# Norms applied on ScalarE, four token buffers, whole FFN products and a new instruction order in an eight-core audio tower

## The edit

The token weights get a buffer and a transfer of their own, ahead of the rest of that pack; the tensors `tok_act` grow from two buffers to four. The application of both norms goes from VectorE to ScalarE, as one activation with a bias that GpSimd makes. The experts are ranked by one comparison matrix summed along both axes, in place of two comparisons. The FFN product `inner` and its two halves are made for all 508 columns at once, except in the last tile. The calls of all engines and the PSUM banks are ordered anew, with other numbers of `hold_clock` matmuls.

```diff
-        tok_params = sb("tok_params", [128, 3 * D + 1 + EYE])
+        w_tok = sb("w_tok", [128, 2 * D])
+        tok_params = sb("tok_params", [128, D + 1 + EYE])
...
-        tok_act = sb("tok_act", [128, 2, 2, DZ])
+        tok_act = sb("tok_act", [128, RT, 2, DZ])          # RT = 4
...
+        def parts(n):
+            if n < NE * NG - 1:
+                return (slice(0, GW),)
+            return (slice(0, HALF), slice(HALF, GW))
...
+            load_token_weights()
             load_params()
...
             # pool
+            def norm_shift(k, n):
+                pool.wait_ge(s[("rstd1", "rstd2")[k]], n + 1)
+                pool.tensor_scalar(shift[:, k, n:n + 1], mv[:, k, n, 0:1], rstd[:, k, n:n + 1], -1.0,
+                                   ALU.mult, ALU.mult).then_inc(s[("shift1", "shift2")[k]], 1)
...
             def inner_los(n):
-                for m in range(2):
-                    pool.wait_ge(s["inner_hi_done"], 2 * n + m + 1)
+                for m, part in enumerate(parts(n)):
+                    pool.wait_ge(s["inner_hi_done"], n + m + 1)
...
             # act
             def tanh(n):
-                if n >= 2:
-                    act.wait_ge(s["score_done"], n - 1)
+                if n >= RT:
+                    act.wait_ge(s["score_done"], n - RT + 1)
...
+            def norm_apply(k, n):
+                act.wait_ge(s[("shift1", "shift2")[k]], n + 1)
+                if n >= 2:
+                    act.wait_ge(s[("z1_done", "z2_done")[k]], n - 1)
+                act.activation((xn1, xn2)[k][:, n % 2, :], res[:, n, :], ACT.Identity, bias=shift[:, k, n:n + 1],
+                               scale=rstd[:, k, n:n + 1]).then_inc(s[("xn1", "xn2")[k]], 1)
...
             def inner_his(n):
-                for m in range(2):
-                    act.wait_ge(s["inner_done"], 2 * n + m + 1)
+                for m, part in enumerate(parts(n)):
+                    act.wait_ge(s["inner_done"], n + m + 1)
...
             # dve
-            def norm_apply(k, n):
-                dve.wait_ge(s[("rstd1", "rstd2")[k]], n + 1)
-                if n >= 2:
-                    dve.wait_ge(s[("z1_done", "z2_done")[k]], n - 1)
-                dve.tensor_scalar((xn1, xn2)[k][:, n % 2, :], res[:, n, :], mv[:, k, n, 0:1],
-                                  rstd[:, k, n:n + 1], ALU.subtract, ALU.mult).then_inc(s[("xn1", "xn2")[k]], 1)
...
             def inners(n):
                 if n >= 2:
-                    dve.wait_ge(s["inner_lo_done"], 2 * (n - 1))
-                for m in range(2):
-                    part = slice(m * HALF, (m + 1) * HALF)
+                    dve.wait_ge(s["inner_lo_done"], n - 1)
+                for part in parts(n):
                     dve.scalar_tensor_tensor(inner[:, half_, part], h_bank(n, 1)[:, part], inner_scale[:],
                                              silu[:, half_, part], ALU.mult, ALU.mult).then_inc(s["inner_done"], 1)
...
-                count_above(rank_, masked_, h, E)
+                then(dve.tensor_tensor(not_below, other, own, ALU.is_ge))
+                then(dve.tensor_tensor(places[:, h, :, :, 0:E], not_below, before, ALU.mult))
...
+                then(dve.tensor_reduce(rank_, places[:, h, :, :, 0:E + 1], AX.X, ALU.add))
+                then(dve.tensor_reduce(losses, places[:, h, :, :, 0:E].rearrange("p b i j -> p b j i"), AX.X, ALU.add))
+                then(dve.tensor_tensor(rank_, rank_, losses, ALU.subtract))
...
             # pe: token_layer(0, 0)
-                        pe.wait_ge(s["tok_params"], 16)
+                        pe.wait_ge(s["tok_weights"], 16)
...
             # pe: down(n)
-                    if b % 2 == 0:
-                        pe.wait_ge(s["inner_lo_done"], 2 * n + 1 + b // 2)
+                    if b == 0:
+                        pe.wait_ge(s["inner_lo_done"], n + 1)
+                    if b == 2 and len(parts(n)) == 2:
+                        pe.wait_ge(s["inner_lo_done"], n + 2)
...
             # pe: the list
-            hold_clock(4, 2)
+            hold_clock(5, 2)
             window_scores(0)
-            hold_clock(2, 2)
+            hold_clock(3, 2)
             window_scores(1)
-            hold_clock(7, 2)
+            hold_clock(8, 2)
...
-            hold_clock(1, 6, ("max_done", 24))
...
-            hold_clock(4, 0, ("silu_done", 3))
...
+            queries(2, 7, ("att_done", 5))
+            hold_clock(3, 1, ("max_done", 20))
+            max_scores(0, 7, ("maxT_copied", 7))
...
+            hold_clock(2, 1, ("max_done", 20))
...
+            hold_clock(3, 1, ("max_done", 20))
+            weighted(6, ("exp_done", 21))
...
+            hold_clock(3, 1, ("max_done", 20))
+            rows(2, ("inner_done", 1), ("silu_done", 2))
...
-            hold_clock(4, 6, ("acc_done", 14))
+            hold_clock(1, 5, ("acc_done", 13))
```

More of the change, by code:

```diff
@@ L40 @@
 RING = 3
+RT = 4
+ON_PE = 8
 THIRDS = (6, 3, 0)
@@ L50 @@
 BANK = {
[L51 to L64, removed]
[4 rows of a table removed]
+    "tok": (0, 1, 2, 0, 4, 2, 0, 7),
+    "pooled": (0, 3, 3, 3, 0, 3, 0, 3),
+    "h": (0, 3, 3, 5, 1, 0, 6, 3),
+    "z1T": (1, 5, 2, 3, 5, 5, 5, 7),
+    "lat": (5, 4, 4, 3, 4, 4, 4, 2),
+    "maxT": (6, 3, 4, 6, 7, 7, 4, 7),
+    "val": (1, 7, 2, 1, 3, 1, 2, 5),
+    "q": (5, 1, 7, 4, 0, 4, 0, 4, 1, 3, 0, 5, 5, 5, 2, 2, 0, 4, 7, 4, 6, 2, 5, 6),
+    "max": (3, 6, 5, 3, 1, 6, 6, 5, 4, 2, 2, 0, 1, 7, 5, 7, 2, 0, 7, 1, 4, 4, 7, 2),
+    "s": (3, 6, 6, 5, 4, 3, 6, 3, 0, 4, 7, 5, 6, 5, 0, 3, 6, 5, 4, 6, 2, 5, 6, 2),
+    "ctx": (6, 3, 6, 5, 0, 0, 2, 6),
+    "att": (0, 0, 3, 6, 6, 0, 7, 7),
+    "z2T": (7, 5, 5, 4, 4, 2, 3, 7),
+    "gate": (4, 7, 5, 4, 6, 2, 5, 6),
[4 rows of a table added]
     "amax": (1,),
@@ L565, in mark_lower, with mark_places @@
                     pool.memset(lower[:, i, 0:i], 1.0).then_inc(s["lower_set"], 1)
+            def mark_places():
+                for i in range(E):
+                    ins = pool.memset(places[:, :, :, i, E:E + 1].rearrange("p g b c -> p (g b) c"), float(E - 1 - i))
+                ins.then_inc(s["places_set"], 1)
+            mark_places()
             mark_lower()
@@ L622, in _ @@
+            join_band(7)
+            first_lo(6)
+            latent_copy(6)
+            residual(0)
+            norm_eps(0, 7)
+            norm_rstd(0, 7)
+            norm_shift(0, 7)
+            norm_eps(1, 0)
             residual(1)
-            first_lo(6)
-            latent_copy(5)
-            norm_eps(0, 7)
+            first_lo(7)
+            norm_rstd(1, 0)
+            norm_shift(1, 0)
+            second_lo(0)
             norm_eps(1, 1)
-            norm_rstd(0, 7)
+            residual(2)
@@ L653, in _ @@
+            inner_los(1)
             residual(7)
-            second_lo(5)
+            norm_rstd(1, 6)
             inner_los(2)
+            add_pair(0)
+            norm_shift(1, 6)
             inner_los(3)
-            norm_eps(1, 6)
+            second_lo(6)
             norm_eps(1, 7)
-            norm_rstd(1, 6)
             norm_rstd(1, 7)
-            second_lo(6)
+            add_pair(1)
+            norm_shift(1, 7)
+            add_pair(2)
+            inner_los(4)
             second_lo(7)
-            inner_los(4)
@@ L664, in _ @@
-            add_pair(2)
             inner_los(5)
@@ L889, in _ @@
             high_halves()
-            copy_h(1)
+            copy_z1T(0)
             tanh(4)
-            copy_z1T(0)
+            tanh(5)
+            norm_apply(0, 1)
             window_exp(3)
+            first_hi(1)
             copy_pooledT(2)
@@ L905, in _ @@
             query_hi(2, 0)
+            copy_z1T(1)
             window_exp(4)
+            window_exp(5)
+            norm_apply(0, 2)
+            first_hi(2)
             latent_low_rows(1)
@@ new lines, in _ @@
+            first_hi(3)
+            exps(0, 0)
+            copy_z1T(3)
+            copy_h(4)
+            exps(1, 0)
+            copy_maxT(1)
+            copy_h(5)
+            exps(2, 0)
+            latent_low_rows(3)
+            latent_again(3)
+            norm_apply(0, 4)
+            latent_high_rows(3)
+            first_hi(4)
+            copy_pooledT(6)
+            copy_ctxT(0)
+            query_hi(0, 3)
+            exps(0, 1)
+            exps(1, 1)
+            norm_apply(0, 5)
@@ L983, in _ @@
             exps(1, 3)
             exps(2, 3)
-            copy_z1T(7)
-            copy_z2T(1)
+            copy_maxT(4)
+            latent_low_rows(6)
+            copy_h(7)
+            latent_again(6)
+            copy_maxT(5)
+            latent_high_rows(6)
+            copy_ctxT(2)
+            query_hi(0, 6)
+            query_hi(1, 6)
+            query_hi(2, 6)
             copy_ctxT(3)
-            copy_maxT(5)
+            norm_apply(0, 7)
+            first_hi(7)
             exps(0, 4)
@@ L991, in _ @@
             exps(2, 4)
-            latent_low_rows(6)
+            exps(0, 5)
+            norm_apply(1, 0)
+            exps(1, 5)
```

(243 more changed lines are left out.)

722 lines of the change are left out of this document (260 added, 462 removed), and 8 rows, old and new, of the table BANK.

## The computation

```python
def tower(x):                                   # x: 64 x 256 x 192, float32
    # patch pooling: windows of 4 frames, stride 2 -> 127 rows per item
    A = tanh(x @ W_w.T + W_b + b)
    s = A @ V_w + V_b
    w = softmax(s[windows of 4])
    h = (sum over a window of w * x) @ P_w.T + P_b
    # attention, 12 heads of 16, latent rank 64, on the normed rows
    z = layernorm(h)
    lat = z @ basis_w.T
    mats = core / 12 + head_residual - mean(head_residual)
    probs = softmax(lat @ mats[head] @ lat.T / 8)
    h = h + probs @ (z @ value_w.T + value_b)
    # FFN: 8 experts in 4 groups (best 2 groups, then best 2 experts) and a shared one
    z = layernorm(h)
    sig = sigmoid(z @ gate_w.T)
    cw = normalised sig of the 2 chosen experts, 0 elsewhere
    y = sum over e of cw[e] * ((silu(z @ w1[e].T) * (z @ w3[e].T)) @ w2[e].T)
    return h + y + shared expert(z)
```

## Where the time went without the edit

| | |
|---|---|
| median of 3 executions | 166.8 us (166.42 to 168.85) |
| the profiled execution | 166.88 us, span of its slowest core (core 7) 165.0 us |
| spans of the eight cores | 158.5 to 165.0 us |
| granted TensorE clock, mean over the span | core 7 0.959, core 1 0.996 (its span 160.2 us) |
| busy on core 7 | PE 148.7 us (90%), DVE 125.6 (76%), ACT 104.5 (63%), POOL 96.8 (59%) |

### Its profile

One profiled execution on the slowest core, in us unless ns is written; L12 is line 12 of the kernel. 1 busy time (PEld: TensorE's weight loads), 2 busy tenths in 40 slices (PEclk: granted clock), 3 DMA queues, 4 the chain that ended last, 5 costly groups with the idle time before them and its releaser, 6 DMA issues. The chain is left out here.

```text
span 165.0 us, 3838 instructions; the slowest of 8 cores (158.5 to 165.0 us)
## 1 busy us (share of the span) xinstructions
PE 148.7 (90%) x1210; PEld 104.5 (63%) x1210; DVE 125.6 (76%) x348; ACT 104.5 (63%) x266; POOL 96.8 (59%) x174
## 2 busy tenths in 40 slices
PE   7499999899999999799599999979999995999970
PEld 2297689898978886586467346635654662657550
DVE  0004977999999999896987799889968999646342
ACT  3012148656598856888989899874856655478640
POOL 5022669958838724642710237698996586299770
PEclk9956999999999999999955999999999999999999
DMA  4999998206321744133264000000100000300003
GB/s 90 233 298 236 232 369 346 107 0 149 88 56 29 158 104 110 40 75 77 62 154 87 1 1 4 0 0 2 21 2 0 6 0 0 95 0 4 0 0 95
DMA packets 8008, 13.74 MB, mean 83 GB/s; under 512 B 2131, under 2 KB 6219, under 8 KB 7733
## 3 DMA queue, kind: packets, MB, share of 16 engines
q1 hardware_dynamic: 7877, 13.30, 30.9%
q10 hardware_dynamic: 112, 0.20, 0.7%
HBM read 7.85 MB, written 0.78 MB: 52 GB/s over the span
## 5 line engine op out<-in xcount | busy, mean ns | idle before, releaser
L557 POOL TENSOR_TENSOR inner_lo<-inner,inner_hi 128x254 f16<-128x254 f32 x36 | 24.6, 708 | 12.2 <-ACT inner_hi L872 12.2
L1675 PE MATMUL psum<-z2T,w_hi 128*128 128x508 f16 x108 | 29.3, 379 | 2.0 <-DVE inner L1348 1.9
L1348 DVE SCALAR_TENSOR_TENSOR inner<-psum,inner_scale,silu 128x254 f32<-128x254 f32 x36 | 15.3, 475 | 9.6 <-ACT silu L859 9.5
L544 POOL TENSOR_TENSOR res<-res,pair 127x384 f32<-127x384 f32 x17 | 17.5, 1031 | 2.7 <-ACT pair L849 2.1
L1675 PE MATMUL psum<-z2T,w_lo 128*128 128x508 f16 (+1 forms) x54 | 18.9, 379 | 0.0
L1675 PE MATMUL psum<-w_hi,inner_hi 128*127 128x192 f16 x72 | 18.1, 251 | 0.5 <-POOL inner_lo L557 0.5
L1675 PEld LDWEIGHTS psum<-z2T,w_hi 128*128 128x128 f16 x108 | 9.4, 96 | 13.7 <-issue 2.6
L872 ACT ACTIVATE inner_hi<-inner 128x254 f16<-128x254 f32 x36 | 13.4, 410 | 7.0 <-PE psum L1675 4.0
L1675 PE MATMUL psum<-w_hi,inner_lo 128*127 128x192 f16 x72 | 17.7, 246 | 0.0
L1675 PE MATMUL psum<-w_lo,inner_hi 128*127 128x192 f16 x72 | 17.7, 246 | 0.0
L859 ACT ACTIVATE silu<-psum,power 128x508 f32<-128x508 f32 x18 | 12.1, 684 | 8.3 <-PE psum L1675 8.2
(11 more groups left out here) (153 smaller groups left out, 399.8 us busy)
## 6 DMA issues: line engine op xcount, KB each, us to landing
q_a<-q_pair SPq DMA_DIRECT2D x32, 95.2 KB, 2.2
w_raw<-in_w SPq DMA_DIRECT2D x2, 1152.0 KB, 21.6
frames<-in_x SPq DMA_DIRECT2D x4, 386.0 KB, 13.8
q_b<-q_lows SPq DMA_DIRECT2D x16, 95.2 KB, 2.2
xT<-in_x_t SPq DMA_DIRECT2D x3, 392.0 KB
w_raw<-in_w SPq DMA_DIRECT2D x1, 864.0 KB, 17.4
head_params<-in_head_pack SPq DMA_DIRECT2D x1, 609.0 KB, 9.2
attn_params<-in_attn_pack SPq DMA_DIRECT2D x1, 428.0 KB, 10.5
```

The source lines that it names most:

```text
L544: pool.tensor_tensor(rows, rows, pair[:, n % 2, :, :], ALU.add).then_inc(s["pair_added"], 1)
L557: pool.tensor_tensor(inner_lo[:, half_, part], inner[:, half_, part], inner_hi[:, half_, part], ALU.subtract).then_inc(s["inner_lo_done"], 1)
L1348: dve.scalar_tensor_tensor(inner[:, half_, part], h_bank(n, 1)[:, part], inner_scale[:], silu[:, half_, part], ALU.mult, ALU.mult).then_in ...
L1675: return pe.matmul(out_, lhsT, rhs, start=start, stop=stop)
```

## Expected

The prediction took TensorE, busy in 90% of the span, to bound the kernel. Its terms, 1.0 + 1.7 + 1.5 + 0.5 = 4.7 us, gave 162.1 us, 8 times in 10 between 157.0 and 167.0.

## Timing with the edit

The edit cost 1.3% of the run time.

| | before | after |
|---|---|---|
| median of the compared executions | 166.73 us (20) | 168.03 us (20) |
| ratio, with its 95% interval | 1 | 1.0127 (1.0090 to 1.0164) |
| first token activation done (this and the rows below: median of the 8 cores in the trace) | 9.4 us | 8.1 us |
| last token activation done | 40.8 us | 42.3 us |
| last softmax exponential done | 99.4 us | 97.8 us |

The changed kernel is 1.3% slower, where 2.8% faster was forecast.

The account below looks back on a forecast made before the run.

Parts of the forecast that it names:

- The relief of VectorE: Before the 80 us gap: taking 16 norm operations, 7.5 us, off full VectorE, with new fillers, wins 1.5 us.
- The start: From 5 to 15 us: token weights landing earlier save half of TensorE's 2.1 us wait for the token pack, 1.0 us.
- its clock: From 5 to 15 us: earlier start and three more filler matmuls avoid half of 3.4 us clock loss, 1.7 us.
- Whole products: In the FFN: 17 whole products replace 34 halves, with less fixed cost on three engines, winning 0.5 us.
- The gap at 80 to 90 us and its low clock: TensorE goes idle there and low clock costs 3.4 us; 1.5 us of gap and clock loss was to be won.
- The other side: FFN: later hand-over costs 0.3 us in 17 tiles, 5 us, giving 170.8 us; slower by over 2%: 0.10.
- Its side clause: Within the 170.8 us case: clock losses merely move, so only the 1.0 us won at the start remains.

## Looking back

### Why the prediction was wrong

The main cause, as far as the runs show it, is the move of the norms from VectorE to ScalarE and GpSimd. Moved alone in the kernel before, they made it 4.0% slower (172.46 us, ratio to before 1.0397, 1.0342 to 1.0453). All other parts together, in the instruction lists of the kernel before (the old order), made no measurable difference (ratio 0.9966, 0.9905 to 1.0027). All parts with the norms, in the old order, had a ratio of 1.0274 (1.0216 to 1.0332), and the changed kernel, with the same parts in the new order, 1.0127. Added up along this way, the norms cost 3.1% and the new order gives back about half of it.

This is shown for the old order. What the norms cost inside the new order is open: with the norms put back on VectorE there, the kernel took 175.83 us (ratio 1.0619), but VectorE's list was not made for them. And the new order has a cost of its own, its low clock from 20 to 40 us, of which more below.

- **The relief of VectorE, 1.5 us forecast.** This is the step that failed. The prediction counted work taken from a full VectorE as a gain, and put the other side at nothing with "ScalarE takes on about as much, where it is nearly full too, so I take no more". In the old order the move cost 3.1 to 4.0%, about 5 to 6.5 us, where 1.5 us was to be gained. VectorE did get free, but the norm got onto ScalarE's list and one step farther down its chain. With the norms alone moved, TensorE's wait for the normed rows' low halves rose from 1.0 to 4.0 us on one core, and to 3.5 us or more on all eight. From 80 to 100 us ScalarE was busy for 19.68 us of 20 on that core, and for 18.07 us before (18.4 to 19.0 us in the mean of the eight cores).
- **What the prediction left out: the extra GpSimd step.** The bias is a 264 ns operation between the scale and the norm, 16 times. With this step alone put into the kernel before, and VectorE still applying the norms, the time rose by 2.5% (169.75 us, ratio 1.0246, 1.0181 to 1.0310), and VectorE's waits for the norm's operands went from 1.6 to 5.2 us. That run also gives GpSimd 16 operations more to do, 4.2 us; the longer wait and the longer list were not told apart. How the 4.0% divides between this step and ScalarE's time is open, since no run put the norms on ScalarE without the step.
- **The start, 1.0 us, and its clock, 1.7 us.** The mechanism was right at its place: on core 7 the stretch from 10 to 15 us went from 17 matmuls at a granted clock of 0.51, the lower level of 1.2 GHz, to 32 at 1.00, and three more filler matmuls (matmuls on zeros) stand there. Its worth at the end was mis-sized. With all parts but the norms in the old order the first token activation was 1.5 us earlier and the last matmul 0.2 us; from the last exponential to the ninth silu that run took 1.3 us longer, and with the whole products alone the kernel took 0.9 us longer there. In the changed kernel the clock loss moved: 20 to 40 us shows 0.83 to 0.91 on six of the eight cores, where it was 1.00 on all. In the mean of the eight cores it is 0.90, an estimate of 1.9 us of TensorE's work not done. The new order has it with the norms on VectorE as well (0.83 to 0.91 on seven cores), and the old order with all parts does not (0.98 on one core, 1.00 on seven), so it is not the norms that bring it. What in the new order does was not tested.
- **Whole products, 0.5 us gained.** Alone, in the kernel before, they cost 0.55% (166.87 us, ratio 1.0055, 1.0005 to 1.0104), 0.9 us. One whole product is shorter than two halves (743 ns against 950), but TensorE waits longer: 2.4 and 1.0 us for `inner`, and 1.1 us for its low half, on a core that waited 1.9 and 0.4 us. In the new order the last nine tiles did go faster, 29.2 us from the ninth to the last silu against 30.1 us (medians of eight cores).
- **The gap at 80 to 90 us and its low clock.** The 1.5 us were to come from here, with new fillers behind the freed VectorE. Instead the gap came later and grew: on core 7 TensorE was busy for 8.15 of the 10 us from 80 to 90 us before, and is for 10.98 of the 15 us from 85 to 100 us. One stall of 2.0 us there stands behind a ScalarE norm that waits for its bias, while VectorE makes low halves of the FFN weights beside a slowed GpSimd. With five groups of those halves moved later the FFN began 3.3 us earlier on one core, but the moved halves then held up a product for 4.6 us, and the kernel took 169.66 us, 2.6% slower than before. So what that stall costs the changed kernel is open, and which order would pay was not found. The new order also runs 33 filler matmuls where the old one runs 27 (without the eight at the very start); whether the added ones cost time was not tested.
- **The other side.** The rival named for a slower kernel was the later hand-over of the whole products, at 170.8 us. Alone they cost 0.9 us, not 5. Its side clause, that the clock losses merely move, did come out. The measured 168.03 us lies on its side, but mainly for a reason that was not among the rivals.

The Trainium skill, page "Perfetto Trace Analysis", section "Optimizing Scalar/DVE Operations", says that offloading work to ScalarE may make sense where VectorE is saturated. Here VectorE was busy in 17.75 us of the 20 from 80 to 100 us and ScalarE in 18.07 (core 1 of the kernel before), and the offload alone cost 4.0%; the measurement decides.

The Trainium skill, page "ScalarE: Activation LUTs", section "What ACT_TABLE_LOAD costs", states 186 ns plus 0.833 ns per element for an ACTIVATE with immediates and about 93 ns more for each pointer operand. By it an estimate for 192 elements with scale and bias as pointers is 532 ns; the trace agrees with 546 ns, and has 379 ns as the median of the same norm on VectorE.

### What to carry to other kernels

Moving an operation to another engine moves its place in a chain and in an in-order list; price both, and count every helper operation that the other form of it needs, however small. Compare two engines in the stretch where the bottleneck waits (ScalarE 18.07 and VectorE 17.75 us of 20 on core 1 before), not over the span (65% and 78% of it on that core). Test a part in the order it did not come with, and everything but that part too: the pair told the norms (4.0%) from the rest (nothing measurable). Such a sum holds for the order it was measured in; taken out of the order that was made around it, the same part gave 175.83 us and no answer.

### What the runs showed of the hardware

A one-column GpSimd add took 1.49 us beside VectorE operations with two inputs in SBUF (the weight halves, 0.6 to 0.8 us each, in a row), 0.90 us beside one of 0.79 us, and 0.22 us at its shortest. The Trainium skill, page "SBUF — State Buffer", section "Who interferes with whom", states that a VectorE instruction with two SBUF inputs contends with a GpSimd instruction that reads SBUF; the trace agrees, and here it held up a latency chain: in the changed kernel the norm behind that add waited 1.98 us. A GpSimd power of one column took 0.57 us as the median, more than twice the add's 0.23.
